# Layer 1: the rows of one tile in fourteen picked by TensorE out of SBUF instead of gathered

### What is the reference?

```
s, v = x[:, :64], x[:, 64:].reshape(n, 32, 3)
ss, vv = s[src], v[src]                       # 160 floats of the source's row, for each edge
e0, e1 = sh[:, 0:1], sh[:, 1:4]               # 4 harmonics of the edge
out0 = C0 * (ss * e0 @ W1 + einsum('eui,ei->eu', vv, e1) * INV3 @ W2)
p3 = (ss @ W3)[:, :, None] * e1[:, None, :] * INV3
p4 = einsum('eui,uw->ewi', vv * e0[:, :, None], W4) * INV3
p5 = einsum('eui,uw->ewi', cross(vv, e1[:, None, :]), W5) * INV6
m = concatenate([out0, (C1 * (p3 + p4 + p5)).reshape(-1, 96)], axis=1)
m_agg = segment_sum(m, dst, num_segments=n)
h = per-irrep linear of m_agg (Ws, Wv)
x = layernorm(x + (x + relu(h)))
```

### What does the change do?

In layer 1, for every second chunk from chunk 4 on, the last of the seven tiles isn't gathered. Its 128 rows are made in SBUF: at the start `keep["rows"]` is cut into three bfloat16 parts. For each such tile, TensorE spreads the 128 source numbers over a bank, VectorE compares them with the numbers of all nodes (49 blocks of 128, in two pieces, one in each chunk), and TensorE multiplies the 49 blocks of zeros and ones with the 49 blocks of the three parts side by side (480 columns) into one bank. ScalarE copies the bank to `fetched_rows`. The window sum of an even chunk takes that tile as three products, one for each part, so nine products and not seven. The rows of `sc` and `x` of layer 0 are given free before layer 1.

```
--- before.py
+++ after.py
@@ -66,6 +66,12 @@
 SPLIT_AFTER = 4
 assert NG * G == NT and BATCHES * QUADS == NT - 1 and XT_GROUPS * GROUP_BATCHES == BATCHES
 LOOPS = NCH // RING
+
+FETCHED_TILE = CH - 1
+HALVES = 2
+FETCHES = (NCH - RING) // HALVES
+PIECES = [0, (NT + 1) // 2, NT]
+PIECE_BLOCKS = PIECES[1]
 
 ROW = NY * D
 BLOCKS = ROW // P
@@ -438,6 +444,16 @@
         else:
             chosen = psum("chosen", [P, 512])[:, 0:CH * WIN].rearrange("p (k n) -> p k n", n=WIN)
             late_chosen = chosen
+            names = sb("fetched_names", [P, FETCHES + 2])
+            row_parts = sb("row_parts", [P, NT, 3, D], BF16)
+            part_rest = sb("part_rest", [P, NG, G, D])
+            fetched_rows = sb("fetched_rows", [P, HALVES, 3, D])
+            name_columns = sb("name_columns", [P, P])
+            node_ids = sb("node_ids", [P, NT])
+            lane = sb("lane", [P, 2])
+            match = sb("match", [P, 2, PIECE_BLOCKS, P], BF16)
+            name_banks = [psum("name_bank_even", [P, 512]), psum("name_bank_odd", [P, 512])]
+            fetch_banks = [psum("fetch_bank_even", [P, 512]), psum("fetch_bank_odd", [P, 512])]
 
         rows_in = [sem(f"rows_in_slot{q}_") for q in range(RING)]
         radial_in = [sem("radial_in_even"), sem("radial_in_odd")]
...
@@ -536,7 +560,15 @@
 
             if isinstance(c, int) and c == NCH - 1:
                 return 16 * ((lap(i, h, RING) - 1) * CH + REAL_TILES - (NCH - 1) * CH)
+            if not weighted and h % HALVES == 0:
+                return lap(i, h, RING) * (16 * (CH - 1)) + 16
             return lap(i, h, RING) * (16 * CH)
+
+        def fetch_of(i, h):
+            return i * (RING // HALVES) + h // HALVES
+
+        def is_fetched(c, k):
+            return not weighted and k == FETCHED_TILE and c % HALVES == 0 and c >= RING
 
         @block.gpsimd
         def _(pool):
@@ -550,8 +582,13 @@
                 for k in range(min(CH, REAL_TILES - c * CH)):
                     t = c * CH + k
                     rows = P if t < REAL_TILES - 1 else LAST_ROWS
+                    if is_fetched(c, k):
+                        continue
+                    place = gathered[0:rows, h, k, :]
+                    if not weighted and k == FETCHED_TILE and c % HALVES == 0:
+                        place = fetched_rows[0:rows, c // HALVES, 0, :]
                     pool.indirect_dma_start(
-                        gathered[0:rows, h, k, :], None, table,
+                        place, None, table,
                         bass.IndirectOffsetOnAxis(keep["src"][0:rows, t:t + 1], axis=0),
                     ).then_inc(rows_in[h], 16)
 
@@ -660,16 +697,20 @@
 
                 pe.wait_ge(window_added, n + 1)
                 pe.wait_ge(made, count)
-                for k in range(CH):
-                    mm = pe.matmul(window[:, 0:width], spread[:, h % 2, k, :],
-                                   product[:, h % 2, k, :] if weighted else gathered[:, h, k, :],
-                                   start=(k == 0), stop=(k == CH - 1))
+                rows = [(k, product[:, h % 2, k, :] if weighted else gathered[:, h, k, :]) for k in range(CH)]
+                if not weighted and h % HALVES == 0:
+                    rows[FETCHED_TILE:] = [(FETCHED_TILE, fetched_rows[:, h // HALVES, part, :]) for part in range(3)]
+                for k, row in rows:
+                    mm = pe.matmul(window[:, 0:width], spread[:, h % 2, k, :], row,
+                                   start=(k == 0), stop=row is rows[-1][1])
                 mm.then_inc(window_ready, 1)
                 pe.reg_add(passes, passes, 1)
 
             def sum_windows(c, i, h):
                 if not weighted:
                     pe.wait_ge(rows_in[h], rows_landed(c, i, h))
+                    if h % HALVES == 0:
+                        pe.wait_ge(fetch_copied, fetch_of(i, h) + 1)
                 if weighted:
                     sum_window(h, pe.snap(passes), w_used, (c + 1) * NB)
                 else:
@@ -706,8 +747,30 @@
                                    start=(k == 0), stop=(k == BLOCKS - 1))
                 mm.then_inc(mapped, 1)
 
+            def spread_names(i, odd):
+
+                pe.wait_ge(name_copied, i + 1)
+                pe.matmul(name_banks[odd][:, 0:P], name_columns[:], keep["identity"][:],
+                          start=True, stop=True).then_inc(names_spread, 1)
+
+            def fetch_piece(c, i, h):
+                half, odd = h % HALVES, h // HALVES
+                if half == 0:
+                    pe.wait_ge(fetch_copied, fetch_of(i, h) + 1)
+                pe.wait_ge(match_made, c + 1)
+                if half == 0:
+                    spread_names(fetch_of(i, h) + 1, 1 - odd)
+                for b in range(PIECES[half], PIECES[half + 1]):
+                    mm = pe.matmul(fetch_banks[odd][:, 0:3 * D], match[:, half, b - PIECES[half], :],
+                                   row_parts[:, b, :, :].rearrange("p a f -> p (a f)"),
+                                   start=(b == 0), stop=(b == NT - 1))
+                mm.then_inc(match_used, 1)
+
             begun, done = node_counter(pe, "pe_begun"), node_counter(pe, "pe_done")
             pe.sem_inc(transposed, 1)
+            if not weighted:
+                spread_names(0, 0)
+                pe.wait_ge(part_copied, 3 * NG)
             if weighted:
                 make_hidden(0, 0, 0)
                 make_weights(0)
@@ -723,6 +786,8 @@
                     if_ready(pe, i, begun, turn_node)
                 if h == 2:
                     if_begun(pe, begun, done, map_node)
+                if not weighted and not is_last(c, RING):
+                    fetch_piece(c, i, h)
 
             over_chunks(pe, step)
             over_rest(pe, begun, turn_node, map_node)
@@ -813,7 +878,31 @@
                         if_begun(act, begun, done, take_results)
                     if h == 3:
                         if_begun(act, begun, closed, close_node)
-
+                    if h % HALVES == 1 and not is_last(c, RING):
+                        act.wait_ge(names_spread, fetch_of(i, h) + 2)
+                        copy_name(fetch_of(i, h) + 2)
+                        act.wait_ge(match_used, c + 3)
+                        act.wait_ge(chunk_summed, c)
+                        nc.scalar.copy(fetched_rows[:, h // HALVES, :, :].rearrange("p a f -> p (a f)"),
+                                       fetch_banks[h // HALVES][:, 0:3 * D]).then_inc(fetch_copied, 1)
+
+                def copy_name(i):
+                    nc.scalar.copy(name_columns[:], names[:, bass.ds(i, 1)].broadcast_to([P, P])).then_inc(
+                        name_copied, 1)
+
+                act.wait_ge(names_made, 1)
+                copy_name(0)
+                for part in range(3):
+                    for g in range(NG):
+                        rows = slice(g * G, (g + 1) * G)
+                        if part == 0:
+                            value = keep["rows"][:, rows, :]
+                        else:
+                            act.wait_ge(part_taken, (part - 1) * NG + g + 1)
+                            value = part_rest[:, g, :, :]
+                        nc.scalar.copy(row_parts[:, rows, part, :], value).then_inc(part_copied, 1)
+                act.wait_ge(names_spread, 1)
+                copy_name(1)
                 over_chunks(act, finish_nodes)
                 over_rest(act, begun, turn_out, take_results, close_node)
                 act.wait_ge(result_stored, 16 * NT)
@@ -950,6 +1039,20 @@
                         add_window(n)
                 dve.sem_inc(chunk_summed, 1)
 
+            if not weighted:
+                first, apart = RING * CH + FETCHED_TILE, HALVES * CH
+                nc.vector.memset(names[:, FETCHES:], 0.0)
+                nc.vector.tensor_copy(names[:, 0:FETCHES],
+                                      keep["src"][:, first:first + (FETCHES - 1) * apart + 1:apart]
+                                      ).then_inc(names_made, 1)
+                nc.vector.memset(fetched_rows[:, :, 1:, :], 0.0).then_inc(fetch_copied, HALVES)
+                for part in range(2):
+                    for g in range(NG):
+                        rows = slice(g * G, (g + 1) * G)
+                        value = part_rest[:, g, :, :] if part else keep["rows"][:, rows, :]
+                        dve.wait_ge(part_copied, part * NG + g + 1)
+                        nc.vector.tensor_tensor(part_rest[:, g, :, :], value, row_parts[:, rows, part, :],
+                                                ALU.subtract).then_inc(part_taken, 1)
             if weighted:
                 dve.wait_ge(keep["y_in"], 32)
             dve.sem_inc(window_added, 1)
@@ -990,10 +1093,42 @@
                     split_in_three(nc, dve, raw[:], rest[:], parts).then_inc(split, 1)
                 if not weighted and h == 3:
                     if_ready(dve, i, begun, normalise_node)
+                if not weighted and not is_last(c, RING):
```

(54 more changed lines are left out.)

### What did one profiled run look like?

The page is one execution under the profiler, slowest core; times in us unless marked ns, Lnnn a source line. Parts: engine busy times, 40 slices in busy tenths (PEclk is TensorE's granted clock), DMA queues, the critical chain, the costliest instruction groups (busy, mean ns, idle before and its releaser), DMA issues. The chain is left out here.

```text
span 4065.7 us, 61763 instructions
## 1 busy us (share of the span) xinstructions
PE 2637.1 (65%) x11427; PEld 2102.3 (52%) x11595; DVE 1857.9 (46%) x4789; ACT 497.3 (12%) x1583; POOL 2978.6 (73%) x3139
## 2 busy tenths in 40 slices
PE   4787787888888888877844555545545455454454
PEld 3555555555555555555634444444444444444454
DVE  4666676666666666666722222222222222222222
ACT  1122121221221212211220000000000000000000
POOL 4777777777777777777637777777777777777775
PEclk7989899998888888988966666666666666666666
DMA  9556555555555555555433333333333333333333
GB/s 284 168 168 170 158 139 137 135 138 135 135 133 133 136 130 133 137 131 133 126 93 95 93 92 96 96 92 96 93 96 95 91 94 96 93 96 97 92 98 81
DMA packets 442750, 491.32 MB, mean 121 GB/s; under 512 B 140112, under 2 KB 364144, under 8 KB 442448
## 3 DMA queue, kind: packets, MB, share of 16 engines
q0 software_dynamic: 150656, 258.88, 26.9%
q1 hardware_dynamic: 172640, 141.04, 11.5%
q10 hardware_dynamic: 119408, 90.96, 7.3%
HBM read 376.21 MB, written 114.37 MB: 121 GB/s over the span
## 5 line engine op out<-in xcount | busy, mean ns | idle before, releaser
L553 POOL DMA_INDIRECT gathered<-x_table,edge_src x1563 | 1482.9, 949 | 533.6 <-issue 475.8
L553 POOL DMA_INDIRECT gathered<-src_table,edge_src x1563 | 1490.6, 954 | 509.6 <-issue 468.7
L664 PE MATMUL window<-gathered,spread 128*128 128x160 f32 x3150 | 875.0, 467 | 972.6 <-DMA gathered<-x_table,edge_src 951.8
L664 PEld LDWEIGHTS window<-gathered,spread 128*128 128x128 f32 x3150 | 795.2, 320 | 1043.7 <-issue 985.2
L664 PE MATMUL window<-product,spread 128*128 128x320 f32 x3150 | 1056.4, 495 | 226.8 <-DVE slab L935 196.1
L664 PEld LDWEIGHTS window<-product,spread 128*128 128x128 f32 x3150 | 684.1, 221 | 492.4 <-issue 313.0
L929 DVE TENSOR_TENSOR slab<-window,slab 128x160 f32<-128x160 f32 x225 | 73.1, 325 | 1265.3 <-PE window L664 1255.4
L649 PE MATMUL w_banks<-fc,hidden 64*128 64x192 f32 x3136 | 398.5, 354 | 177.6 <-DVE spread L914 140.3
L897 DVE TENSOR_TENSOR product<-w_banks,gathered 128x192 f32<-128x192 f32 x1568 | 489.1, 348 | 0.0
L892 DVE TENSOR_TENSOR product<-w_banks,gathered 128x256 f32<-128x256 f32 (+1 forms) x896 | 343.2, 383 | 254.5 <-DMA gathered<-src_table,edge_src 192.1
L649 PEld LDWEIGHTS w_banks<-fc,hidden 64*128 64x128 f32 x3136 | 291.9, 190 | 265.0 <-DVE spread L914 183.0
(11 more groups left out here) (129 smaller groups left out, 938.9 us busy)
## 6 DMA issues: line engine op xcount, KB each, us to landing
slab<-total SPq DMA_DIRECT2D x452, 80.0 KB
total<-slab SPq DMA_DIRECT2D x450, 80.0 KB
sums<-total SPq DMA_DIRECT2D x98, 320.0 KB, 3.3
radial<-radial_parts ACTq DMA_DIRECT2D x224, 128.0 KB
radial_parts<-parts ACTq DMA_DIRECT2D x165, 168.0 KB
gathered<-src_table,edge_src POOLq DMA_INDIRECT x1563
gathered<-x_table,edge_src POOLq DMA_INDIRECT x1563, 2.6
total<-zeros ACTq DMA_DIRECT2D x55, 320.0 KB
```

The costliest lines, as they stand in the source:

```text
L553: pool.indirect_dma_start(gathered[0:rows, h, k, :], None, table, bass.IndirectOffsetOnAxis(keep["src"][0:rows, t:t + 1], axis=0),).then_i ...
L664: mm = pe.matmul(window[:, 0:width], spread[:, h % 2, k, :], product[:, h % 2, k, :] if weighted else gathered[:, h, k, :], start=(k == 0) ...
```

### How long did it take before?

| | before |
|---|---|
| median of 3 runs | 4072.64 us (4068.53 to 4073.27) |
| the profiled execution | 4067.52 us, its span 4065.7 us |
| PE, PEld busy | 65%, 52% |
| DVE, ACT, POOL busy | 46%, 12%, 73% |
| layer 1 | from about 2030 us to the end |
| chain that ended last | POOL 36%, issue 12% |

### Faster or slower?

Change in run time: -3.2%.

The changed kernel takes 3940.93 us (median of 4 runs, 3939.98 to 3943.14) against 4070.79 us (4 runs, one more than in the table above); the ratio is 0.9682, 95% interval 0.9665 to 0.9698. That is 130 us less, with the interval 123 to 136 us.

A forecast was written before the change was run, and what follows sets the result against it. GpSimd's gathers bound layer 1; after the change TensorE, at 16.8 us a pair, would set the pace. A gain of 0.7 x 110 = 77 us, less 5 to 10 us at the start, led to 4000 us, range 3940 to 4110.

The forecast's parts named there:

- the sign: Whole kernel: faster with chance 0.73, same 0.04, slower 0.23.
- the ceiling: Layer 1's gathers: one of 14 left out for each pair of chunks, over 110 pairs at most 137 us gained.
- What bounds the kernel: Layer 1: GpSimd's gathers, one after another, 17.5 us for a pair of chunks, 16.2 us after the change.
- The cost of the picking on TensorE: TensorE in layer 1: 16.2 us a pair at the high clock, 16.8 us at 0.93 to 0.97; 77 us gained.
- the 49 matmuls: TensorE, layer 1: 49 bfloat16 matmuls of 480 columns at 0.20 us each, 9.8 us for a pair.
- the window sums: TensorE, layer 1: 9 + 7 products of two halves add 4.6 us for a pair.
- the node work: TensorE, layer 1: about 1.1 us for a pair of chunks.
- names and gaps: TensorE, layer 1: 0.7 us for a pair of chunks.
- The clock: TensorE in layer 1: granted clock rises from 0.65 to 0.93 to 0.97 once TensorE hardly waits.
- VectorE: Layer 1: a comparison of about 3.3 us a chunk, with 2.6 us of now, fits in 8.1 us.
- The start: Cutting the rows holds TensorE back about 25 us, mostly inside the ring of four chunks; 5 to 10 us lost.
- The way to the slower side: TensorE: clock stays 0.85 or matmuls cost 0.24 us, 18.3 to 19 us a pair; kernel near 4190 us.

### Why the sign and the ceiling were right, and the gain 1.8 times as large as forecast

**The main cause.** Layer 1 runs at the pace at which GpSimd issues gathers, one each 1.25 us, and the change leaves out 110 of 1563: 110 x 1.2534 = 137.9 us, of which 130 us are measured. With the 110 gathers put back and all of the picking kept, the kernel took 4070.2 us, the time of before (ratio 1.0005). With the picking taken out and the gathers left out it took 3932.2 us, the time of the changed kernel within the intervals. So the gain is the gathers' time, and the picking is hidden. The forecast of 4000 us missed by 59 us. That the time still fell inside the range of 3940 to 4110 us, by 0.9 us, was luck: the whole ceiling taken off the time before, 4072.6 - 137 = 3936 us, lies outside it.

**What bounds the kernel.** The prediction said GpSimd, at 1.25 us for a gather, and put the ceiling at 137 us. Both hold: after the change all idle time of GpSimd in the middle of layer 1 is its own issue (375.0 us of 375.0).

**The cost of the picking on TensorE: the term that was mis-sized.** The prediction took 16.8 us of TensorE for a pair of chunks, more than the 16.2 to 16.3 us that GpSimd needs, and so gave TensorE the pace and cut the gain to 0.7 x 110 = 77 us. That TensorE would set the pace is the step that failed. The 16.8 came in two steps: 16.2 us at the full clock, and a clock of 0.93 to 0.97. Both were too dear. The granted clock in the middle of layer 1 was 1.00. And with ten more matmuls for a pair, when TensorE did set the pace, 13 gathers took 17.42 us; less 2.03 us for the ten that is 15.4 us for TensorE's own pair. By the parts, forecast and measured: 9.8 and 9.9 us for the 49 matmuls, 4.6 and 4.3 for the window sums, 1.1 and 1.0 for the node work, 0.7 and 0.2 for names and gaps. Either step put right would have taken the limit from TensorE or nearly so: 16.2 us at a clock of 1.00 is level with GpSimd, and 15.4 us at 0.965 is 16.0 us, by the same division that the forecast used.

The waits in the trace had shown less room than there was: 59.3 us in 94.5 pairs, 0.6 us a pair, where 0.9 to 1.0 us was free (15.4 us against GpSimd's 16.3 to 16.4). The rest is how busy time is counted: a bfloat16 matmul is counted busy for 0.366 us, though in a stream the next one starts after 0.202. Against the distances between starts in the kernel with ten more, TensorE's matmuls in the changed kernel started late by 72 us in all in the 67 pairs from 2600 to 3700 us, 1.1 us a pair, and only 0.66 us of that shows as idle time.

**The clock.** The forecast read 0.90 from layer 0, where TensorE was 81% busy. There TensorE still stops for other engines in each chunk: from 100 to 2020 us of the changed kernel it waited 204 us for VectorE's additions to the slab and 115 us for its `spread`. In layer 1 after the change it hardly stops, with 96% of the time busy. The Trainium skill says in "TensorE: Matmul & The Clock Gate", "What's actually happening", that the clock is gated by how busy the array has lately been; the trace agrees, with 0.65, 0.71, 0.98 and 1.00 where TensorE was busy 51%, 56%, 92% and 96%. The clock itself brought nothing: at 0.71, without the picking, the kernel was as fast as at 1.00.

**VectorE.** The comparison was put at 3.3 us for 3200 elements and took 3.49 us. What VectorE does besides was put at 2.6 us a chunk, where 461 us in 205 chunks of the kernel before are 2.25 us. VectorE was 69% busy in layer 1 and did not hold up GpSimd, as forecast; TensorE waited 7.0 us for its `spread` in 1550 us.

**The start.** Cutting the rows into three parts held TensorE's first window sum back to 2108.89 us, 22 us behind the first gather, where it had been 10 us behind it. The ring of four chunks took all of it: no two gathers in the train start over 1.5 us apart, but for one distance of 2.29 us at the second gather, which the kernel with the picking left out shows too and whose cause is open. The 5 to 10 us that were written off for the start did not come, but for that 1 us.

**What the forecast did not have.** The remaining gathers became slower, 1.2596 us from start to start for 1.2534, 9.1 us in all, since more of them (80 of 873 for 23 of 877) met a VectorE operation at the wrong moment: 54 the comparison with the window's nodes that `spread` is made from, 26 the last tensor_scalar of a node's rows. That is chance more than a price of the picking. With two more matmuls for a pair only 31 of 876 were long, and that kernel took 3932.5 us, 8 us less than the changed one, though their intervals overlap. With one input of the comparison moved from SBUF to PSUM no gather was long; that kernel took 3926.6 us. It shows the cause for the 54 alone, since the 26 went by a shift in time.

**The way to the slower side.** It was named as a clock of 0.85 or 0.24 us for a matmul, near 4190 us. The clock was 1.00 and the matmul 0.202 us. But it was not far: ten more matmuls for a pair, 2.0 us more on TensorE, and the kernel took 4069.6 us, all of the gain gone.

### What carries over to other kernels?

Where one engine issues at a fixed price, work that leaves that engine is worth its full price as long as the engine that takes it over stays below the new pace; add up both engines for one period and compare, before judging by busy shares (96% busy was not the limit here). For an engine whose clock falls when it waits, cost the new work at the clock it will have once the waits are filled, not at that of a stage where it still stops. Before taking a gain as the end, add a little work to the engine that got it: two more matmuls that fit and ten that do not tell the room better than the waits do, since the last instruction before a wait is counted busy to its end.

### What did the runs show of the hardware?

- A gather by GpSimd and a VectorE operation with two inputs in SBUF hinder each other. In the changed kernel the gathers that began 0.15 to 0.40 us before the end of such an operation (0.46 us long) took 0.98 to 1.17 us for 0.95. Where the gather began only 0.04 to 0.10 us after the operation, the gather took its 0.95 us and the operation was at times the longer one, 0.48 to 0.51 us (29 operations with ten more matmuls for a pair, 3 in the changed kernel). With one of the two inputs in PSUM, 879 of 879 gathers took the short time and none of 135 operations was longer than 0.46 us. The Trainium skill says in "SBUF — State Buffer", "Who interferes with whom", that a VectorE instruction with two SBUF inputs contends with a GpSimd instruction that reads SBUF, through an interface that they share; the runs agree, and show that in a gather it matters only at one early moment, and lengthens it by up to 0.2 us.
- A gather of 128 rows of 160 floats cost GpSimd 1.251 us from start to start, the median in layer 1 of all seven traces, with TensorE busy 51% of the time or all of it.
- At the full clock a bfloat16 matmul of 480 columns followed the one before it after 0.202 us, though each had new weights (49 in 9.92 us), and a half of a float32 product of 160 columns after 0.136 us (14 in 1.90 us).
